# Six passes with barriers between them, written as one straight program for four images

**Profile.** The page is one execution under the profiler, slowest core; times in us unless marked ns, Lnnn a source line. Parts: engine busy times, 40 slices in busy tenths (PEclk is TensorE's granted clock), DMA queues, the critical chain, the costliest instruction groups (busy, mean ns, idle before and its releaser), DMA issues. The chain is left out here.

```text
span 892.3 us, 17730 instructions
## 1 busy us (share of the span) xinstructions
PE 700.5 (79%) x7005; PEld 507.5 (57%) x7021; DVE 520.9 (58%) x1244; ACT 346.8 (39%) x798; POOL 138.0 (15%) x251
## 2 busy tenths in 40 slices
PE   6648984478999788678999788687998787875596
PEld 6335862335776567535776567535777476453276
DVE  0553434565544588665544588675544897753566
ACT  0233322535533435325533435335543451454331
POOL 4120015100102232000102132000112230001100
PEclk9956977569998879969999879969998998798799
DMA  9405000050000000050000000000000000000000
GB/s 171 88 0 97 1 1 1 1 97 1 3 2 1 1 1 2 13 99 1 2 2 1 1 0 2 13 1 1 3 1 2 1 1 13 1 2 1 1 1 13
DMA packets 23853, 14.41 MB, mean 16 GB/s; under 512 B 14426, under 2 KB 23642, under 8 KB 23770
## 3 DMA queue, kind: packets, MB, share of 16 engines
q1 hardware_dynamic: 16426, 10.86, 6.7%
q10 hardware_dynamic: 7344, 2.39, 1.7%
HBM read 12.16 MB, written 1.09 MB: 15 GB/s over the span
## 5 line engine op out<-in xcount | busy, mean ns | idle before, releaser
L1250 DVE TENSOR_REDUCE pmax<-bank 128x1 f32<-128x512 f32 (+14 forms) x288 | 152.1, 537 | 123.4 <-PE bank L648 57.4
L895 ACT ACTIVATE pt<-bank 128x512 f32<-128x512 f32 (+4 forms) x328 | 141.3, 462 | 107.4 <-PE bank L621 33.2
L720 PE MATMUL bank<-ht_m,wt_hi 128*128 128x384 bf16 (+3 forms) x264 | 90.5, 349 | 31.5 <-DVE hid L1410 31.1
L738 PE MATMUL bank<-w2s,hid 128*128 128x128 f32 (+4 forms) x792 | 106.5, 280 | 0.4 <-DVE hid L1410 0.4
L738 PEld LDWEIGHTS bank<-w2s,hid 128*128 128x128 f32 (+2 forms) x792 | 102.2, 191 | 5.9 <-DVE hid L1410 0.9
L645 PE MATMUL bank<-fk,fq 128*32 128x352 bf16 (+6 forms) x232 | 86.5, 378 | 22.4 <-PEq L1443 10.4
L927 ACT ACTIVATE silu<-bank 128x384 f32<-128x384 f32 (+2 forms) x132 | 59.5, 463 | 101.1 <-PE bank L721 100.0
L631 PE MATMUL bank<-v,pt 128*128 128x65 f32 (+3 forms) x648 | 87.6, 278 | 5.8 <-ACT pt L895 5.7
L721 PE MATMUL bank<-ht_m,wt_lo 128*128 128x384 bf16 (+3 forms) x264 | 89.8, 347 | 0.0
L631 PEld LDWEIGHTS bank<-v,pt 128*128 128x128 f32 (+3 forms) x648 | 77.4, 185 | 15.3 <-issue 5.0
L666 PE MATMUL bank<-fqm,fk 128*128 128x128 bf16 (+1 forms) x720 | 69.4, 213 | 21.0 <-ACT pt L895 19.0
(11 more groups left out here) (225 smaller groups left out, 1248.4 us busy)
## 6 DMA issues: line engine op xcount, KB each, us to landing
xs<-in_x SPq DMA_DIRECT2D x8, 1024.0 KB, 10.9
hid<-in_w ACTq DMA_DIRECT2D x4, 320.0 KB
out_dram<-res SPq DMA_DIRECT2D x4, 192.0 KB, 2.3
pt<-bias_ext SPq DMA_DIRECT2D x1, 576.0 KB, 7.1
pt<-in_w ACTq DMA_DIRECT2D x1, 340.0 KB, 12.8
hid<-in_tok_w SPq DMA_DIRECT2D x1, 288.0 KB
out_dram<-res SPq DMA_DIRECT2D x4, 64.0 KB, 1.7
const<-in_const ACTq DMA_DIRECT2D x1, 212.5 KB, 2.6
```

The source lines that it names most:

```text
L720: nc.tensor.matmul(dst, wt(wt_hi, first + c, r), ht_m[:, a:z], start=True, stop=False)
L738: last = nc.tensor.matmul(dst[0:w, C * e0:C * (e0 + ne)], hid[0:r, t % 2, c, q0:q0 + w], w2s[0:r, C * blk:C * (blk + ne)], start=(c == 0), ...
L895: nc.scalar.activation(pt[0:kw, g % PT_RING, 0:m * w], bank[2 + g % 2][0:kw, 0:m * w], ACT.Exp, scale=scale_).then_inc(s_exp, 1)
L1250: nc.vector.tensor_reduce(parts[:, n:n + 1], bank[g % 2][0:w, 0:cols[1] - cols[0]], AX.X, ALU.max).then_inc(s_red, 1)
```

**Timings so far.**

| Pass | Stretch, us | Length | TensorE | VectorE | ScalarE | Granted clock |
|---|---|---|---|---|---|---|
| first | 0 to 72.4 | 72.40 | 42.48 | 24.81 | 16.68 | 0.80 |
| start | 72.4 to 181.1 | 108.70 | 77.44 | 47.93 | 35.12 | 0.74 |
| loop, turn 0 | 181.1 to 378.3 | 197.20 | 165.81 | 126.36 | 84.84 | 0.91 |
| loop, turn 1 | 378.3 to 579.6 | 201.30 | 165.79 | 126.38 | 84.87 | 0.90 |
| last but one | 579.6 to 754.7 | 175.10 | 148.40 | 115.81 | 74.35 | 0.92 |
| last | 754.7 to 892.3 | 137.60 | 100.63 | 79.62 | 50.97 | 0.85 |

**Reference program.**

```python
# x (4, 64, 128, 64), txt (4, 32, 64)
h = _L0_tok_ref(x, L0_tok_W)                 # patches of 16, stride 8, real FFT, @ W.T: (4, 1024, 64)
h = concatenate([h, txt], axis=1)            # (4, 1056, 64)
# attention 1, on n = _layernorm(_layernorm(h), ln1)
q, k, v = split(n @ qkv_w + qkv_b, 3)
attn = softmax(q @ k.T + bias_table[j - i + N - 1]) * scale
h = h + _layernorm((attn @ v) @ proj_w + proj_b, ln2)
# block 2, on x = _layernorm(h)
y = causal attention(rope(q), rope(k), v)    # 4 heads of 16, 2 heads of k and v
x = x + y @ wo.T
flat = _rmsnorm(x, ln2_w)
weights = top-2 of softmax(flat @ router_w.T), renormalized
out = sum over 8 experts of weights[:, e] * ((silu(flat @ w1[e].T) * (flat @ w3[e].T)) @ w2[e].T)
h = h + x + out
```

**Change tried.** All passes become one list of steps, each with its image number; one plan numbers all of it, and one block runs it without a loop. Semaphores are not cleared between passes: every wait is for a count that goes on over the images. Where a barrier had kept two uses of a bank or buffer apart, a wait stands now (after_up, after_down, s_qm, s_w2c). The load of the next image's x is issued when the last tokenizer product of the image before has been taken, no longer at the pass's start. The diff is cut, shown without regard to indentation.

```diff
-ORDER_FIRST = [[("fold", 0)]] + TOK_X + place(TOK_HEAD + TOK_TAIL, (WEIGHTS, WEIGHTS_AT))
-ORDER_START = A1 + place(X_END + HEADS, (TOK_X + TOK_HEAD + TOK_TAIL, START_AT))
-ORDER_FULL = A12_TOK + place(MOE + MOE_END, (X_END + HEADS, X_AT), (TOK_HEAD + TOK_TAIL, NEXT_AT))
-ORDER_LAST1 = A12_END + place(MOE + MOE_END, (X_END + HEADS, X_AT))
-ORDER_END = A2 + Y_MID + MOE + MOE_END
+SETUP = {"fold", "wa", "wt", "w2blocks", "rel", "relq", "w2"}
+SHIFT = {e[0]: n for n, steps in ((2, TOK_X + TOK_HEAD + TOK_TAIL), (1, A1 + X_END + HEADS)) for s in steps for e in s}
+def of_pass(b, steps):
+    return [[(e[0], 0 if e[0] in SETUP else b + SHIFT.get(e[0], 0)) + e[1:] for e in s] for s in steps]
+ORDER = of_pass(-2, [[("fold", 0)]] + TOK_X + place(TOK_HEAD + TOK_TAIL, (WEIGHTS, WEIGHTS_AT)))
+ORDER += of_pass(-1, A1 + place(X_END + HEADS, (TOK_X + TOK_HEAD + TOK_TAIL, START_AT)))
+for _b in range(B - 2):
+    ORDER += of_pass(_b, A12_TOK + place(MOE + MOE_END, (X_END + HEADS, X_AT), (TOK_HEAD + TOK_TAIL, NEXT_AT)))
+ORDER += of_pass(B - 2, A12_END + place(MOE + MOE_END, (X_END + HEADS, X_AT)))
+ORDER += of_pass(B - 1, A2 + Y_MID + MOE + MOE_END)
...
+        up_in, down_in = [0] * 6, [0] * 6
         for at, s in enumerate(order):
-            kind, i = s[0], s[1]
-            self.first.setdefault(kind, at)
+            kind, b, i = s[0], s[1], s[2]
+            self.first.setdefault((kind, b), at)
+            self.scores.setdefault((kind, b), ns)
+            self.exps.setdefault((kind, b), nk)
             if kind in ("S1", "S2"):
                 self.score[s] = ns
+                self.after_up[s], up_in[ns % 2] = up_in[ns % 2], 0
...
+            if kind == "up":
+                nu += 1
+                for k in range(2):
+                    up_in[2 * pair(i * NC + s[3]) + k] = nu
+            if kind == "down" and (i + 1) % NC == 0:
+                down_in[4 + (2 * CHUNK_TILES + i // NC) % 2] = NT * b + 2 * CHUNK_TILES + i // NC + 1
...
+        return sum(k in among and at <= self.first[step] for (k, _), at in self.first.items())
...
-        def run_pass(plan, by, b_tok):
-            has_tok, has_y, has_end = "tok" in plan.names, "up" in plan.names, "ln2a" in plan.names
-            is_first, is_last = "fold" in plan.names, "ln2a" not in plan.names
+        plan = Plan(ORDER)
-            def taken(eng, name, k):
+        def taken(eng, name, b, k):
-                n = plan.job[name, k]
+            n = plan.job[name, b, k]
...
-                if has_tok:
-                    load_x(sp, b_tok, s_xload)
-                    if has_end:
-                        sp.wait_ge(s_h1, 1)
-                    if is_first:
+                load_x(sp, 0, s_xload)
...
-                if has_y:
-                    sp.wait_ge(s_res, 6)
-                    sp.dma_start(out[by][0:6 * P, :].rearrange("(i p) c -> p i c", p=P), res[:, 0:6, :]).then_inc(s_out, 16)
-                    sp.wait_ge(s_res, NT)
-                    sp.dma_start(out[by][6 * P:FULL * P, :].rearrange("(i p) c -> p i c", p=P), res[:, 6:FULL, :]).then_inc(s_out, 16)
-                    sp.dma_start(out[by][FULL * P:, :], res[0:REST, FULL, :]).then_inc(s_out, 16)
-                    if is_last:
-                        sp.wait_ge(s_out, 48)
+                def tok(b, g):
+                    if g == 2 and b + 1 < B:
+                        taken(sp, "tok", b, 2)
+                        load_x(sp, b + 1, s_xload)
+                def ln2c(b, _):
+                    if b + 1 < B:
+                        sp.wait_ge(s_h1, b + 1)
+                        sp.dma_start(h0[0:TXT, FULL, :], A["txt"][b + 1]).then_inc(s_txt, 16)
+                def down(b, m):
+                    if m == 0:
+                        sp.wait_ge(s_res, NT * b + 6)
+                        sp.dma_start(out[b][0:6 * P, :].rearrange("(i p) c -> p i c", p=P), res[:, 0:6, :]).then_inc(s_out, 16)
+                    if m == 3 * NC - 1:
+                        sp.wait_ge(s_res, NT * b + NT)
+                        sp.dma_start(out[b][6 * P:FULL * P, :].rearrange("(i p) c -> p i c", p=P), res[:, 6:FULL, :]).then_inc(s_out, 16)
+                        sp.dma_start(out[b][FULL * P:, :], res[0:REST, FULL, :]).then_inc(s_out, 16)
+                steps = {"tok": tok, "ln2c": ln2c, "down": down}
+                for s in plan.order:
+                    if s[0] in steps:
+                        steps[s[0]](*s[1:])
+                sp.wait_ge(s_out, 48 * B)
...
+                def score_bank(*s):
+                    g = plan.score[s]
                     if g >= 2:
                         pe.wait_ge(s_red, g - 1)
+                    if plan.after_up[s]:
+                        pe.wait_ge(s_u, plan.after_up[s])
...
+                def S1(b, i, n):
+                    if b == i == n == 0:
+                        pe.wait_ge(s_lo, len(wt_banks))
+                        pe.wait_ge(s_w2c, len(w2_banks))
+                    if i == n == 0:
                         for k in range(6):
-                            taken(pe, "stack1", k)
+                            taken(pe, "stack1", b, k)
+                        if b >= 1:
+                            pe.wait_ge(s_qm, b)
...
+                    if n == 0 and NT * b + PLACE[i] >= 1:
+                        pe.wait_ge(s_ao2, NT * b + PLACE[i])
+                    if plan.after_down["V2", b, i, n]:
+                        pe.wait_ge(s_res, plan.after_down["V2", b, i, n])
+                    pe.wait_ge(s_exp, plan.exp["E2", b, i, NH - 1, n] + 1)
...
-                        pe.wait_ge(s_red, plan.scores)
-                        pe.wait_ge(s_exp, plan.exps)
+                        pe.wait_ge(s_red, plan.scores["up", b])
+                        pe.wait_ge(s_exp, plan.exps["up", b])
                     if n == 2:
-                        pe.wait_ge(s_ao2, NT)
-                        if "S1" in plan.names:
-                            pe.wait_ge(s_ao1, NT)
+                        pe.wait_ge(s_ao2, NT * (b + 1))
+                        pe.wait_ge(s_ao1, NT * min(b + 2, B))
...
-                def stack1(k):
+                def stack1(b, k):
-                    if k == 0 and "E1" in plan.names:
-                        dve.wait_ge(s_st, plan.exps)
-                        nc.vector.memset(qm[C:C + 2, :], 0.0)
+                    if k == 0 and b >= 1:
+                        dve.wait_ge(s_st, plan.exps["stack1", b])
+                        nc.vector.memset(qm[C:C + 2, :], 0.0).then_inc(s_qm, 1)
...
-                    pool.wait_ge(s_out, 48)
-                    nc.gpsimd.sem_clear(range(s_out.num, s_out.num + 1))
+                    if b >= 1:
+                        pool.wait_ge(s_out, 48 * b)
...
-        run_pass(Plan(ORDER_FIRST), None, 0)
-        run_pass(Plan(ORDER_START), None, 1)
-        with nc.Fori(0, B - 2) as b:
-            run_pass(Plan(ORDER_FULL), b, b + 2)
-        run_pass(Plan(ORDER_LAST1), B - 2, None)
-        run_pass(Plan(ORDER_END), B - 1, None)
```

More of the change, by code:

```diff
@@ L223, in __init__ @@
     def __init__(self, order):
-        order = sum(order, [])
-        self.order, self.names = order, {s[0] for s in order}
+        self.order = order = sum(order, [])
         self.first = {}
         self.score, self.exp, self.job, self.used, self.output = {}, {}, {}, {}, {}
-        ns = nk = nv = 0
+        self.scores, self.exps = {}, {}
+        self.after_up, self.after_down = {}, {}
+        ns = nk = nv = nu = nd = 0
+        up_in, down_in = [0] * 6, [0] * 6
         for at, s in enumerate(order):
-            kind, i = s[0], s[1]
-            self.first.setdefault(kind, at)
+            kind, b, i = s[0], s[1], s[2]
+            self.first.setdefault((kind, b), at)
+            self.scores.setdefault((kind, b), ns)
+            self.exps.setdefault((kind, b), nk)
             if kind in ("S1", "S2"):
                 self.score[s] = ns
+                self.after_up[s], up_in[ns % 2] = up_in[ns % 2], 0
                 ns += 1
@@ L236, in __init__ @@
                 self.exp[s] = nk
+                self.after_up[s], up_in[2 + nk % 2] = up_in[2 + nk % 2], 0
                 assert nk < PT_RING or nk - PT_RING in self.used, "the ring of exponentials is too short"
@@ L240, in __init__ @@
                 nv += 1
-                for e in [("E1", i, s[2])] if kind == "V1" else [("E2", i, h, s[2]) for h in range(NH)]:
+                for e in [("E1", b, i, s[3])] if kind == "V1" else [("E2", b, i, h, s[3]) for h in range(NH)]:
                     self.used[self.exp[e]] = nv
-                self.output[kind, i] = nv
+                self.output[kind, b, i] = nv
+                k = 5 if kind == "V1" else 4
+                self.after_down[s], down_in[k] = down_in[k], 0
+            if kind == "up":
[4 more added lines that the diff above has]
+                down_in[4 + (2 * CHUNK_TILES + i // NC) % 2] = NT * b + 2 * CHUNK_TILES + i // NC + 1
             if kind in self.JOBS:
-                self.job[kind, i] = len(self.job)
```

(10 more changed lines are left out.)

1534 lines of the change are left out of this document (796 added, 738 removed).

**Effect.** Run time went down by 1.7%.

The changed kernel took 879.54 us (median of four runs, 877.68 to 880.39) beside 894.50 us for the kernel before on the same chip: a ratio of 0.9828, 95% interval 0.9810 to 0.9845, 15.0 us less by the medians. The profiled execution took 880.39 us, with a span of 878.5 us against 892.3.

What follows compares the result with a forecast made beforehand. TensorE is busy for most of each pass; at five borders barriers idle VectorE (three) or TensorE (two). 6.94 + 3.08 + 2.55 + 1.78 + 1.0 = 15.35 us, from 895.12 to 879.8; predicted 879.5 us, range 873 to 886.

Steps and rivals of the forecast that it cites:

- The main cause: At the five borders between passes, barriers idle the limiting engine, VectorE at three and TensorE at two; removing them saves 15.35 us.
- The loop's jump: At the loop's jump back VectorE stood 6.94 us, all counted as gain, since TensorE's score matmuls could run under the gating.
- The clock: After the jump back the clock drops from 1.00 to 0.50 all the same; a shorter low stretch gains only some tenths.
- The step that was mis-sized: A ScalarE table load moving between a copy and the first exponential, with few added waits, takes back some tenths of a microsecond.
- the added waits: The few waits added by the change, together with the moved table load, take back about some tenths of a microsecond.
- The way to the other side: Instructions arrive late while loads of x run, some 6 us at each of three, 18 us: about 898 us; slower, chance 0.04.

**Why the prediction was right, and what its sum left out.**

**The main cause.** The forecast was that at the five borders between passes the engine on the path stood still because all engines met there, and that this idle time, 15.35 us, would go. It went: 15.26 us of it in the traces, 12.57 us on VectorE, which closes one pass with the last gated tile and opens the next with row maxima, and 2.69 us on TensorE at the first two borders. With the meeting of the engines alone put back at each border of the straight program, nothing cleared and no loop, the kernel took 891.36 us instead of 878.55. There VectorE waits 2.3 us at each of the three late borders, where in the straight program it waits for nothing.

**The loop's jump.** The forecast counted the whole 6.94 us of VectorE's idle time at the jump back among the borders, without saying how much was the jump. With the two turns written out and all barriers kept, the kernel took 890.55 us, 3.8 us less than before, and the idle time there fell to 2.57 us. So about a quarter of the gain belongs to the jump: in the kernel before TensorE's first product came at 382.57 us, though SyncE had issued its first load of the new turn at 378.86 us. Why TensorE was late there, no run shows.

**The clock.** The forecast said that the clock would drop all the same, since the opening of a pass loads TensorE lightly, and it did. Before, the granted clock fell to 0.50 near 377 us, while TensorE stood still for 8.43 us. After, it fell near 375 us. TensorE had then stood for 2.19 us, waiting for VectorE after its first two score products, and had just begun with products of 32 rows. So the pause became shorter and did not go, and the low stretch was some 14 us long in place of 17. The Trainium skill, "TensorE: Matmul & The Clock Gate", section "HAM oscillation — how this bites in real kernels", tells of pauses of TensorE that bring the low clock. The trace before agrees, with the fall inside the pause of 8.43 us; whether the 2.19 us or the light work brought it in the straight program, no run here separates.

**The step that was mis-sized.** A table load of ScalarE that moves between a copy and the first exponential was said to take back tenths of a microsecond, together with the added waits. It takes 2.35 us. The distance between the row maxima of the small tile (32 tokens) and those of the next tile grew from 7.31, 7.95 and 7.95 us to 8.52 us at the three late borders: 1.21 + 0.57 + 0.57 = 2.35 us. At the loop's border the load of 1.28 us had been hidden ahead of the copy, and now the exponential waits for it. At the two later ones the exponential had waited for it before as well, and the load only starts later, 0.58 us behind the copy's end instead of 0.02. A small exponential set ahead, in ScalarE's idle time, brought the three distances to 7.24, 7.31 and 7.64 us, which shows the load as the cause.

The Trainium skill, "ScalarE activation tables: per-element evaluation and per-set limits", section "Table sets in the compiler and the runtime", says that the back end places table loads per block. By these rows it was the loop and not the block that hid the load: in the loop's block it stood before the first ScalarE instruction, at 381.14 us, in idle time; with the loop written out and every block and barrier kept it stood right before the exponential, at 385.34 us, as it does in the straight program. The Trainium skill, "ScalarE: Activation LUTs", section "What ACT_TABLE_LOAD costs", gives about 1,283 ns for the load and about 1,380 ns more for draining; the load took 1.28 us here, but the exponential began 0.02 us after it, so by these rows the second part isn't paid, and the measurement decides.

**What came on the other side.** TensorE now has two score groups ready for VectorE at an opening. At the three late borders, from the last gated result to the small tile's maxima it took 13.94, 10.07 and 9.54 us before and 6.78, 6.78 and 6.58 us after, 13.4 us less, where the idle time alone was 12.57: 0.8 us more than the idle time. With it the account of the two traces is 15.26 + 0.84 - 2.35 = 13.75 us, and their spans differ by 13.8. That it closes to 0.1 us is partly luck: two runs of one and the same program differed by up to 2.2 us in the middle, with the moment at which the clock fell and came back, and at the second border the same distance of maxima grew from 7.28 to 7.69 us with no load in it, which the account leaves out.

**The number.** That 879.5 us were forecast and 879.54 us measured is luck as well. The forecast started from 895.12 us, and the kernel before took 894.50 us beside the changed one. The medians differ by 15.0 us and the two profiled executions by 13.6 us, and the executions of one kernel spread over about 3 us.

**The way to the other side.** The loads of x, now in a dense stretch, were said to be able to hold up the supply of instructions and to cost 18 us. Nothing of that size shows: with the loads at their old place the kernel took 879.62 us, and 878.55 us with them in the dense stretch.

**What to carry to other kernels.**

Price a barrier between stages by what the engine on the path stands idle there, read as the idle time before its first instruction behind the barrier. In this kernel most of it was waiting for the slowest arrival (by the rows, the queue that issues the stores) and for the first product of the next stage, and very little was the clearing. A loop's jump can also hide things: look at what stood in the idle time, here a table load, for it can move onto the path when the loop goes. When one trace is set against another, compare distances between the same two instructions, since sums over a whole pass carry the clock's jitter of one or two microseconds.

**What the runs showed that was not expected.**

The meeting itself is cheap beside its surroundings: of 2.34 us at a border, 0.95 us were, by the rows, the issue of two stores by SyncE ahead of its arrival. A second barrier with the clearing of all semaphores added 0.23 us. The jump back of a long loop body cost TensorE about 4.4 us (8.43 us of standing against 4.08 us without the jump). And the return of the clock from 1.2 to 2.4 GHz is not fixed to the program: in the second pass it came at about 81 us in one trace and 88 us in another of nearly the same program, with TensorE fully busy in both, and it moved the work behind it by 3 us.
